# Two layers of attention on one core: loops over images, groups and pairs of heads written out

## What was changed

The loops over images, groups and pairs of heads are loops of Python instead of loops of the engines, on all five engines. `b`, `g` and `hp` are then numbers when the program is built, and so is every value of a wait and every offset into a tile or tensor. What is computed, its order on each engine, the semaphores and the barriers stay.

```diff
@@ run_phases
-            with eng.Fori(0, B) as b:
+            for b in range(B):
...
-                with eng.Fori(0, G0) as g:
+                for g in range(G0):
                     proj("na", b, g)
...
-                with eng.Fori(0, G0) as g:
+                for g in range(G0):
                     proj("self", b, g)
...
-                with eng.Fori(0, G1) as g:
+                for g in range(G1):
                     proj("causal", b, g)
...
@@ tensor, na
-                with pe.Fori(0, H0 // 2) as hp:
+                for hp in range(H0 // 2):
@@ scalar, na
-                with act.Fori(0, H0 // 2) as hp:
+                for hp in range(H0 // 2):
@@ vector, na
-                with dve.Fori(0, H0 // 2) as hp:
+                for hp in range(H0 // 2):
```

## The program it belongs to

```python
# layer 0
qkv = x @ W_qkv + b_qkv
x_na = na_attention(qkv_na, rpb)       # 7x7 windows, softmax(q k * scale + bias) v
x_self = self_attention(qkv_self)      # softmax(q k * scale) v over 2304 keys
out = concatenate([x_na, x_self]) @ W_proj + b_proj
# layer 1
att = einsum('bhqd,bhkd->bhqk', q, k) / sqrt(hd) + bias_t + bias_p
att = where(causal, att, -inf)
y = (softmax(att) @ v) @ Wo
# both
x = x + L0(_gn(x));  x = x + L1(_gn(x))
```

## Where the time went without the edit

| | before |
|---|---|
| time, median of 3 runs | 4979.59 us (4971.06 to 4979.63) |
| the profiled execution | 4978.75 us, its span 4977.0 us |
| TensorE (PE) busy | 4573.7 us, 92%, 27056 matmuls |
| VectorE (DVE) busy | 2318.0 us, 47% |
| ScalarE (ACT) busy | 2212.5 us, 44% |
| GpSimd (POOL) busy | 339.4 us, 7% |
| instructions in all | 82848 |
| instruction queues | q8: 228 packets, 3.74 MB; q14: 206 packets, 1.69 MB |

### Its profile

The page is one execution under the profiler, slowest core; times in us unless marked ns, Lnnn a source line. Parts: engine busy times, 40 slices in busy tenths (PEclk is TensorE's granted clock), DMA queues, the critical chain, the costliest instruction groups (busy, mean ns, idle before and its releaser), DMA issues.

```text
span 4977.0 us, 82848 instructions
## 1 busy us (share of the span) xinstructions
PE 4573.7 (92%) x27056; PEld 3405.2 (68%) x27056; DVE 2318.0 (47%) x5894; ACT 2212.5 (44%) x3966; POOL 339.4 (7%) x364
## 2 busy tenths in 40 slices
PE   3899999999989999999968899999998999999998
PEld 2778555555568787878748775545554887878786
DVE  3545665566344343434236456636663333334342
ACT  0545454355335353535316445543552453535352
POOL 0323000000000000000004220000000000000000
PEclk7999999999999999999989999999999999999999
DMA  3532000200130202020153510001002202020202
GB/s 133 113 89 59 14 11 6 47 12 8 36 95 1 46 1 46 1 46 1 34 167 74 113 43 11 10 12 40 13 6 85 45 1 45 1 46 1 46 1 77
DMA packets 87810, 203.62 MB, mean 41 GB/s; under 512 B 13640, under 2 KB 60616, under 8 KB 76112
## 3 DMA queue, kind: packets, MB, share of 16 engines
q1 hardware_dynamic: 87376, 198.20, 15.7%
HBM read 59.44 MB, written 34.91 MB: 19 GB/s over the span
## 4 chain that ended last, share of the span: by engine, by line
PE 85%; DVE 6%; issue 4%; ACT 2%; DMA 2%; DVEq 1%; SPq 1%; ACTq 0%; POOLq 0%
PE SC L740 39%; PE OV L740 31%; PE TP L960 7%; PE TP L740 3%; DVE cmax L1364 3%; PE TP L848 3%; DVE QS L1351 1%; PE TP L881 1%; PE TP L989 1%; DVEq L439 1%; ACT PT L1139 1%; DMA QS<-QL 0%; PE TP L763 0%; PE TP L886 0%; DMA res_d<-XN 0%
## 5 line engine op out<-in xcount | busy, mean ns | idle before, releaser
L740 PE MATMUL OV<-VC,PT 128*128 128x129 f32 (+2 forms) x5856 | 828.9, 279 | 4.6 <-DVE YT L1399 2.2
L740 PEld LDWEIGHTS OV<-VC,PT 128*128 128x128 f32 (+2 forms) x5856 | 741.6, 191 | 60.9 <-DVE YT L1399 23.1
L1385 DVE TENSOR_REDUCE cmax<-SC 128x1 f32<-128x512 f32 (+7 forms) x848 | 496.2, 593 | 609.1 <-PE SC L740 604.1
L1132 ACT ACTIVATE Pb<-SC,nmax 128x512 f32<-128x512 f32 (+7 forms) x848 | 505.9, 609 | 306.5 <-PE TP L960 247.6
L740 PE MATMUL SC<-KST,QS 128*128 128x512 f32 (+8 forms) x1384 | 584.7, 426 | 55.0 <-DMA QS<-QL 37.7
L1139 ACT ACTIVATE PT<-TP 128x512 f32<-128x512 f32 (+2 forms) x848 | 455.5, 539 | 397.1 <-PE OV L740 370.0
L1116 ACT ACTIVATE Pb<-SC 128x768 f32<-128x768 f32 x520 | 421.1, 811 | 406.1 <-PE OV L740 213.6
L740 PE MATMUL SC<-XN,Wg 128*128 128x384 f32 x1536 | 524.4, 505 | 63.4 <-issue 39.9
L1364 DVE TENSOR_REDUCE cmax<-TP 128x1 f32<-128x512 f32 (+1 forms) x952 | 563.2, 622 | 24.8 <-PE TP L740 18.9
L740 PEld LDWEIGHTS SC<-XN,Wg 128*128 128x128 f32 x1536 | 302.9, 198 | 277.7 <-issue 88.7
L960 PE MATMUL TP<-ident,Pb 128*128 128x128 f32 (+2 forms) x2928 | 456.3, 276 | 20.6 <-ACT PT L1139 18.6
(11 more groups left out here) (136 smaller groups left out, 5762.4 us busy)
## 6 DMA issues: line engine op xcount, KB each, us to landing
res<-res_d SPq DMA_DIRECT2D x96, 192.0 KB, 2.3
QS<-QH SPq DMA_DIRECT2D x32, 576.0 KB, 5.9
KST<-KH SPq DMA_DIRECT2D x48, 288.0 KB, 4.8
Wg<-in_wgrp SPq DMA_DIRECT2D x17, 768.0 KB, 7.2
KST<-KL SPq DMA_DIRECT2D x40, 288.0 KB, 4.6
YT<-in_x SPq DMA_DIRECT2D x6, 1536.0 KB, 10.7
res_d<-XN SPq DMA_DIRECT2D x6, 1536.0 KB, 5.7
QS<-QH SPq DMA_DIRECT2D x32, 288.0 KB, 5.4
```

The source lines that it names most:

```text
L740: return nc.tensor.matmul(*args, skip_group_check=True, **kw)
L1132: nc.scalar.activation(Pb[:, p], SC[:, p], ACT.Exp, bias=nmax[:, n % RING:n % RING + 1])\
L1385: nc.vector.tensor_reduce(cmax[:, m + c:m + c + 1], SC[:, o:o + L1_CHUNKS[n % NT][c][1]], AX.X, ALU.max).then_inc(c_cm, 1)
```

## Forecast, written ahead of the run

TensorE was taken to bound the stages inside the loops. From 4979.6 us, 50 us for the jumps back and 15 us for register arithmetic were subtracted, giving 4914 us, with a range of 4875 to 4936 us.

## Measured

The edit saved 2.3% of the run time.

| | before | after |
|---|---|---|
| time, median of 4 runs | 4975.3 us (4970.2 to 4979.6) | 4861.9 us (4855.6 to 4864.9) |
| ratio of the times | | 0.977, 95% interval 0.975 to 0.979 |
| span of the profiled execution | 4977.0 us | 4857.4 us |
| TensorE busy | 4573.7 us | 4527.9 us |
| TensorE idle (span less busy) | 403.3 us | 329.5 us |

The kernel became 113 us faster, against 65 us forecast. The number of matmuls is the same, 27056. In the profiled executions, which lie 120 us apart, TensorE's idle time fell by 73.8 us and its busy time by 45.8 us, for the same work.

The account below looks back on a forecast made before the run.

Parts of the forecast that it names:

- the jumps back: Ends of loop passes: removing the jumps gains about 50 us, after taking off nine barriers of 0.7 us.
- register arithmetic: Working out wait values around hand-overs: may hide in the remaining 157 us of issue; a tenth, 15 us, gained.
- The idle time of the jumps: Thirteen places where loops over images, groups and head pairs go back: 3.70 to 5.43 us of issue each, about 57 together.
- The remainder at the barriers: Nine barriers where jumps go: 0.7 us each stays, judged by 0.72 us from one NA group to the next.
- The way to the other side: Straight code fetched too slowly: a new 4 us TensorE stall in each of 20 attention stages, about 4994 us; slower: chance 0.04.

## Afterwards

### Why the prediction was right in its direction and too small in its size

The measured time is 4861.9 us, 113 us below the kernel before, where 4914 us (65 us below the time it started from) with a range of 4875 to 4936 us had been forecast: 50 us for the jumps back and 15 us for register arithmetic.

**The main cause.** Most of the gain comes from thirteen jumps back. Behind each, TensorE or VectorE stood still for 3 to 5.5 us until the code at the target was there, and at twelve of them the granted clock fell to 0.50 for some of TensorE's next work. With the loops written out but all values of waits still worked out in registers the kernel took 4884.2 us, so 90 of the 113 us came with that step. By the stage times of the profiled executions 80 us lie at the thirteen places themselves, 55 of idle time and 25 of slower work. The other 22 of the 113 us came when the waits' values became constants.

**The idle time of the jumps: right.** The prediction found thirteen places in the chain of waits and added them up to 57 us. At these places TensorE's idle time fell by 55 us.

**The step that failed: nothing was added for the time after the jumps.** The sum held 50 us for the jumps, as idle time less a remainder at the barriers. The measured worth at their places is 80 us, and 25 of it is TensorE's slower work. Behind a causal jump the granted clock was 0.50 for 5 us, in which 8 matmuls ran and not 16. The rows for it were there before the change: the weights' and keys' 128 matmuls of a causal projection took 37.3 us behind a jump (34.8 us in a kernel whose jump was announced), and TensorE's granted clock could be asked for in that stretch. An idle piece of the same 4.35 us, put into the changed kernel by two fills on GpSimd with no jump at all, brought the clock down to 0.53 for the next 5 us; in six places it cost 37.6 us, of which the idle time alone explains 25. The Trainium skill, "TensorE: Matmul & The Clock Gate", section "HAM oscillation — how this bites in real kernels", describes a kernel in which each wait of TensorE lets the clock fall, and the price is paid again after every wait. The trace agrees, with 0.50 behind the jump and 1.00 where the jump is gone.

**The remainder at the barriers: a wrong comparison.** The prediction took 0.72 us between two NA groups for code that simply runs on, and charged 0.7 us for each of nine barriers, 6 us in all. That place has a jump back too: TensorE's branch took 0.3 us there and VectorE's 2.8 us, which held nothing up. In the kernel after, the same place has 0.2 us of queue and issue.

**The registers: too small.** 15 us were put down for the register arithmetic of the waits. The step from values in registers (4884.2 us) to constants (4861.9 us) is worth 22 us, 9.4 of them in the causal attention and 6.0 in the self projections by the stage times. One place where it acts is a barrier: from a causal projection to its attention there were 0.56 us of issue with registers and 0.29 us with constants. VectorE's register work for offsets comes on top: it went together with the jumps, and 9 us were gained with that step in the causal attention, where no loop goes back; about half of them are seen as offset work in the chain. Some 10800 instructions fewer are worth only 22 us because register work can run while its engine is busy: three maxima of VectorE took 1.39 us with a register instruction among them and without it. It also counts for nothing where TensorE is ahead of its waits: the self attention took 1431.0 us with the registers and 1430.2 us without. The 15 us were a tenth of the remaining issue, a share with no row behind it. So of the 48 us by which the forecast fell short, about 25 are the slower work behind the jumps, 5 the remainder at the barriers and some 16 the register work.

**The way to the other side did not come.** A stall on straight code was given as the way to 4994 us. The chain of the kernel after has one piece of issue over 1 us, 1.87 us at the start of the program, and the kernel before has the same. Straight code needed no more fetching, for the two instruction queues moved 5.43 MB before and 4.53 MB after.

**Fetch or branch.** That it is the fetch was shown by announcing the jumps and leaving loops and registers as they were. The idle piece at a causal boundary fell from 4.35 to 1.02 us, the six causal boundaries ran at full clock, and the kernel took 4934.1 us. It kept only 41 us of the gain, in part because leaving a loop became dear: 4.50 us of issue ahead of an output stage, where 0.22 us had been.

### What to carry to other kernels

Look in the chain of waits for pieces of issue of some us at the places where a loop goes back, and then ask for the granted clock just behind them: here each idle us of TensorE at a jump between causal groups or NA pairs cost another 0.4 to 0.7 us in slower matmuls, and 0.1 us at the self groups. A piece of issue beside a register instruction is another matter: ask the engine's timeline whether it was at work all the while. Look at each engine's branch by itself, since the one that stalls need not be the one that bounds the stage. Where a long loop can't be written out, announcing its jump removes the stall at the jump, but the way out of the loop has to be looked at, because it may take the stall over.

### What the runs showed of the hardware that had not been expected

- A jump's price depends on the pass, and on the engine: TensorE went back over 512 records in 0.1 us, over 1287 in 0.3 us and over 1970 in 3.5 to 4.1 us, ScalarE over 337 in 0.2 us and over 507 in 2.5 to 3.2 us, and VectorE took 3.8 to 5.5 us for a pass of only 317 records.
- An idle piece of 4.35 us in the chain, in which TensorE stood still for 5.0 us, by a jump or by a wait, was followed by 5 us at a granted clock of 0.50 to 0.53.
- A register instruction of 0.04 us between two maxima of VectorE cost nothing, because it ran during the first one: three maxima took 1.39 us with it and without it. At a barrier from a projection to its attention, register values cost 0.35 us.
